# Running the sort of the edge list inside the node loop of a graph layer

### Which function is being tuned?

```python
def mlp(h):
    return jax.nn.relu(h @ w1 + b1) @ w2 + b2
row, col = src, dst
msgs = mlp(x[col])
agg = jax.ops.segment_sum(msgs, row, num_segments=x.shape[0])
h = x + mlp(x + agg)
out = (h - mean(h)) / sqrt(var(h) + 1e-5)        # over the 256 features
```

### What does the change do?

Only levels 1 to 4 of the sort stay ahead of the node loop. The other 110 steps are cut into shares of six (the first two) and then mostly three steps, and VectorE does one share at the end of each of its iterations -1 to 36. TensorE turns the keys at the head of one of its iterations when a phase of the sort is done. Up to iteration STAGE the low part of the nodes' columns is computed by Pool. Pool's fetches and the finishing of the lists begin after the sort, so the 196 tiles are fetched in the remaining groups, sometimes two in a group. In all groups but the last two ScalarE normalizes two of the four row tiles, where it was one, and Pool the others. The diff, cut to its core:

```diff
+        SHARE, EARLY = 3, {-1: 6, 0: 6, 1: 3}
+        steps_of = [5 + 6 + 7 + 8] + [n for level in range(9, 16) for n in (level - 8, 8)]
+        shares, phase_end = {}, []
+        turn = -1
+        for q, steps in enumerate(steps_of):
+            first = 0
+            while first < steps:
+                count = EARLY.get(turn, SHARE)
+                if steps - first <= count + 1:
+                    count = steps - first
+                shares[turn] = (q, first, count)
+                first += count
+                turn += 1
+            phase_end.append(turn - 1)
+        turn_after = {end + 1: q for q, end in enumerate(phase_end[:-1])}
+        SORTED = turn
+        STAGE = SORTED + 2
+        COLS = SORTED + 10
+        BY_POOL = STAGE
+        def tiles_by(g):
+            return max(0, min(ET, -(-(g - STAGE) * ET // (NG - STAGE))))
+        fetched_at = [min(g for g in range(NG + 3) if tiles_by(g) >= J * (i + 1)) for i in range(EG)]
...
-            return J if m >= NG - 2 else 1
+            return J if m >= NG - 2 else 2
...
-                if s == 17:
+                if s == COLS:
+                    sp.wait_ge(k_src, 1)
+                    sp.dma_start(prev_col[1:Q, :], src_qf[0:Q - 1, QE - 1:QE]).then_inc(k_cols, 16)
+                    sp.dma_start(next_col[0:Q - 1, :], src_qf[1:Q, 0:1]).then_inc(k_cols, 16)
+                if s == COLS + 12:
...
-                i = (s - 11) // 4
-                if s >= 11 and (s - 11) % 4 == 0 and i < EG:
+                if s - 8 in fetched_at:
+                    i = fetched_at.index(s - 8)
...
-            pool.wait_ge(s_indices, 1)
             for g in range(NG + 3):
-                if g < ET:
-                    fetch_source(g)
+                if g == STAGE + 1:
+                    pool.wait_ge(s_indices, 1)
+                for t in range(tiles_by(g - 1), tiles_by(g)):
+                    fetch_source(t)
+                j = g + 1
+                if 2 <= j < BY_POOL:
+                    if j == 2:
+                        pool.wait_ge(n_low, 2)
+                    pool.wait_ge(n_high, j + 1)
+                    pool.wait_ge(n_layer1, KD * (j - 1))
+                    pool.tensor_tensor(xtl[:, j % 2, :, :], xtt[:, j % NT, :, :], xth[:, j % 3, :, :].bitcast(F32),
+                                       ALU.subtract).then_inc(n_low, 1)
...
-                if g < ET:
-                    find_dst(g)
+                for t in range(tiles_by(g - 1), tiles_by(g)):
+                    find_dst(t)
...
+            def turn_keys(q):
+                pe.wait_ge(k_phase, q + 1)
                 for h in range(HALVES):
-                    last = pe.transpose(turned_ps[:, h * P:(h + 1) * P], keys[:, 0, h * P:(h + 1) * P], ident[:])
+                    if q % 2 == 0:
+                        last = pe.transpose(turned_ps[:, h * P:(h + 1) * P], keys[:, 0, h * P:(h + 1) * P], ident[:])
+                    else:
+                        last = pe.transpose(keys_ps[:, h * P:(h + 1) * P],
+                                            turned[:, steps_of[q] % 2, h * P:(h + 1) * P], ident[:])
                 last.then_inc(k_turned, 1)
-                pe.wait_ge(k_back, at)
-                for h in range(HALVES):
-                    last = pe.transpose(keys_ps[:, h * P:(h + 1) * P], turned[:, (level - 8) % 2, h * P:(h + 1) * P], ident[:])
-                last.then_inc(k_turned, 1)
             for g in range(NG + 1):
+                if g in turn_after:
+                    turn_keys(turn_after[g])
...
                 if g == 1:
+                    pe.wait_ge(s_split2, 1)
+                if g == STAGE:
+                    pe.wait_ge(k_edges, 1)
                     pe.wait_ge(k_src, 1)
...
-            for level in range(1, 9):
+            for level in range(1, 5):
...
+            dve.wait_ge(s_weights, 16 * 4)
+            dve.tensor_copy(ones[:], onesf[:])
+            then(dve.tensor_copy(w1h[:], w1f[:]))
+            dve.tensor_tensor(w1l[:], w1f[:], w1h[:].bitcast(F32), ALU.subtract).then_inc(s_split, 1)
+            def split_second():
+                dve.tensor_copy(w2h[:], w2f[:])
+                dve.tensor_copy(b2parts[:], b2zero[:])
+                then(dve.tensor_copy(b2high[:], b2row[:]))
+                dve.tensor_copy(b2parts[0:1, :], b2row[0:1, :])
+                dve.tensor_tensor(b2parts[32:33, :], b2row[32:33, :], b2high[32:33, :].bitcast(F32), ALU.subtract)
+                dve.tensor_tensor(w2l[:], w2f[:], w2h[:].bitcast(F32), ALU.subtract).then_inc(s_split2, 1)
...
+            levels_5_to_8 = [(level, at) for level in range(5, 9) for at in range(level)]
+            def sort_share(g):
+                q, first, count = shares[g]
+                for at in range(first, first + count):
+                    if q == 0:
+                        level, step = levels_5_to_8[at]
+                        to, source = keys[:, at % 2, :], keys[:, 1 - at % 2, :]
+                        if step == 0:
+                            then(exchange_mirrored(to, source, 1 << level))
+                        else:
+                            then(exchange(to, source, 1 << (level - 1 - step), False))
+                    elif q % 2 == 0:
+                        then(exchange(keys[:, at % 2, :], keys[:, 1 - at % 2, :], 1 << (7 - at), False))
+                    else:
+                        then(exchange(turned[:, 1 - at % 2, :], turned[:, at % 2, :], 1 << (steps_of[q] - 1 - at),
+                                      False))
+                if first + count == steps_of[q]:
+                    if q % 2 == 0 and q < len(steps_of) - 1:
+                        level = 9 + q // 2
+                        dve.tensor_scalar(keys[:, 0, :], keys[:, 1, :], sign[:, level - 8:level - 7], None,
+                                          ALU.mult).then_inc(k_phase, 1)
+                    elif q % 2:
+                        dve.sem_inc(k_phase, 1)
+            def copy_turned(q):
+                dve.wait_ge(k_turned, q + 1)
+                if q % 2 == 0:
+                    then(dve.tensor_copy(turned[:, 0, :], turned_ps))
+                else:
+                    then(dve.tensor_copy(keys[:, 1, :], keys_ps))
...
             def finish_lists(g):
-                if g == 1:
+                sorted_keys = keys[:, 1, :].bitcast(I32)
+                if g == SORTED:
+                    dve.tensor_single_scalar(edge_i[:], sorted_keys, (1 << NUMBER) - 1, ALU.bitwise_and)
+                    then(dve.tensor_single_scalar(code[:], sorted_keys, NUMBER, ALU.logical_shift_right))
+                    dve.tensor_copy(edge_qf[:], edge_i[:]).then_inc(k_edges, 1)
+                if g == SORTED + 1:
+                    then(dve.tensor_scalar(high[:], code[:], float(1 << 16), float(-OVER), ALU.is_ge, ALU.mult))
+                    dve.scalar_tensor_tensor(src_qf[:], high[:], float(-LIFT), code[:], ALU.add,
+                                             ALU.add).then_inc(k_src, 1)
+                if g == STAGE:
...
-            for g in range(1, NG + 3):
+            for g in range(-1, NG + 3):
...
-                if j < NG:
+                if j < 2 or BY_POOL <= j < NG:
+                    if j == BY_POOL:
+                        dve.wait_ge(n_low, BY_POOL)
                     low_x(j)
+                if g == -1:
+                    split_second()
+                if g in turn_after:
+                    copy_turned(turn_after[g])
                 finish_lists(g)
...
                     row_stats(m, n_y, n_stats, n_mv)
+                if g in shares:
+                    sort_share(g)
```

More of the change, by code:

```diff
@@ L113, in gnn_kernel @@
         s_split2 = sem("s_split2")
-        k_ops, k_rows, k_turned, k_back = sem("k_ops"), sem("k_rows"), sem("k_turned"), sem("k_back")
+        k_ops, k_phase, k_turned, k_edges = sem("k_ops"), sem("k_phase"), sem("k_turned"), sem("k_edges")
         k_src, k_cols, k_same, k_out, k_last = (sem(n) for n in ("k_src", "k_cols", "k_same", "k_out", "k_last"))
@@ L182, in _ @@
                 load_node(s)
-            sp.wait_ge(k_src, 1)
-            sp.dma_start(prev_col[1:Q, :], src_qf[0:Q - 1, QE - 1:QE]).then_inc(k_cols, 16)
-            sp.dma_start(next_col[0:Q - 1, :], src_qf[1:Q, 0:1]).then_inc(k_cols, 16)
             def load_edge(i):
@@ L371, in _ @@
                     last.then_inc(k_turned, 1)
-                    pe.wait_ge(s_split2, 1)
-                if g == 12:
+                if g == COLS + 5:
                     pe.wait_ge(k_out, 1)
@@ L536, in _ @@
                     now = 1 - now
+            assert now == 1
             def noted(ins):
@@ L617, in finish_lists @@
                     last.then_inc(s_indices, 1)
-                if g == 6:
+                if g == COLS - 2:
                     dve.wait_ge(k_src, 1)
                     dve.tensor_tensor(same_q[0:Q, 1:QE], src_qf[0:Q, 1:QE], src_qf[0:Q, 0:QE - 1], ALU.is_equal)
-                if g == 7:
+                if g == COLS:
```

(4 more changed lines are left out.)

### What did one profiled run look like?

One profiled execution on the slowest core, in us unless ns is written; L12 is line 12 of the kernel. 1 busy time (PEld: TensorE's weight loads), 2 busy tenths in 40 slices (PEclk: granted clock), 3 DMA queues, 4 the chain that ended last, 5 costly groups with the idle time before them and its releaser, 6 DMA issues.

```text
span 1813.1 us, 32159 instructions
## 1 busy us (share of the span) xinstructions
PE 1625.0 (90%) x10618; PEld 1472.4 (81%) x10618; DVE 1578.1 (87%) x3634; ACT 1257.4 (69%) x1821; POOL 1302.7 (72%) x1773
## 2 busy tenths in 40 slices
PE   0299999999999999999999999999688888878883
PEld 0189999999999999999999999999588877767773
DVE  8889888888888888888888888888599988888893
ACT  0088888888888888888888888888356555555553
POOL 0067777777777777777777777777678888888886
PEclk9999999999999999999999999999799999999997
DMA  4099999999999999999999999998755555555531
GB/s 156 0 323 389 386 392 388 390 391 388 385 389 389 389 388 390 387 388 387 389 386 390 388 391 385 391 388 328 266 184 186 183 172 170 181 167 182 169 114 67
DMA packets 169533, 551.84 MB, mean 304 GB/s; under 512 B 31002, under 2 KB 31338, under 8 KB 169368
## 3 DMA queue, kind: packets, MB, share of 16 engines
q1 hardware_dynamic: 134872, 475.46, 69.3%
q0 software_dynamic: 34496, 74.32, 12.7%
HBM read 295.93 MB, written 256.64 MB: 305 GB/s over the span
## 4 chain that ended last, share of the span: by engine, by line
PE 69%; POOL 16%; DVE 6%; issue 5%; DMA 2%; ACT 1%; POOLq 0%; DVEq 0%
PE out_ps L331 32%; PE hid_ps L322 31%; POOL out_dram L298 8%; PE out_ps L329 5%; POOL md L311 4%; POOL xtt L311 3%; DVE keys L501 2%; POOL spacer L282 2%; DMA out_dram<-ys,out_idx 1%; ACT ys L478 1%; DVE turned L501 1%; DVE xtl L698 0%; DVE xtt L712 0%; PE hid_ps L338 0%; ACT hh L473 0%
## 5 line engine op out<-in xcount | busy, mean ns | idle before, releaser
L271 POOL TENSOR_SCALAR ys<-ys,rstd,shift 128x256 f32<-128x256 f32 x582 | 492.6, 854 | 225.9 <-DVE shift L653 225.9
L331 PE MATMUL out_ps<-w2l,hh 128*128 128x256 f32 x1960 | 555.8, 284 | 0.0
L331 PE MATMUL out_ps<-w2h,hl 128*128 128x256 f32 x1960 | 554.7, 283 | 0.0
L331 PE MATMUL out_ps<-w2h,hh 128*128 128x256 f32 x1960 | 554.0, 283 | 0.0
L322 PE MATMUL hid_ps<-xth,w1h 128*128 128x512 f32 x980 | 388.0, 396 | 2.9 <-DVE hl L718 2.9
L322 PE MATMUL hid_ps<-xth,w1l 128*128 128x512 f32 x980 | 389.7, 398 | 0.0
L322 PE MATMUL hid_ps<-xtl,w1h 128*128 128x512 f32 x980 | 389.0, 397 | 0.0
L331 PEld LDWEIGHTS out_ps<-w2h,hh 128*128 128x128 f32 x1960 | 374.4, 191 | 4.8
L331 PEld LDWEIGHTS out_ps<-w2h,hl 128*128 128x128 f32 x1960 | 374.5, 191 | 0.0
L331 PEld LDWEIGHTS out_ps<-w2l,hh 128*128 128x128 f32 x1960 | 373.7, 191 | 0.0
L433 ACT ACTIVATE hid_ps<-hid_ps,b1c 128x512 f32<-128x512 f32 x392 | 259.6, 662 | 148.6 <-PE hid_ps L322 148.6
(11 more groups left out here) (94 smaller groups left out, 2310.4 us busy)
## 6 DMA issues: line engine op xcount, KB each, us to landing
xtt<-in_xt_dram SPq DMA_DIRECT2D x196, 512.0 KB, 9.2
messages<-ms SPq DMA_DIRECT2D x196, 512.0 KB, 7.3
xs<-in_x_dram SPq DMA_DIRECT2D x195, 512.0 KB, 6.5
out_dram<-ys SPq DMA_DIRECT2D x195, 512.0 KB, 7.9
sources<-xg SPq DMA_DIRECT2D x49, 512.0 KB, 8.7
xs<-sources SPq DMA_DIRECT2D x49, 512.0 KB, 3.8
same<-same_row SPq DMA_DIRECT2D x49, 256.0 KB, 4.0
xg<-in_x_dram,read_idx POOLq DMA_INDIRECT x196
```

The costliest lines, as they stand in the source:

```text
L271: last = pool.tensor_scalar(ys[:, m % NY, j, :], ys[:, m % NY, j, :], rstd[:, m % 3, j:j + 1], shift[:, m % 3, j:j + 1], ALU.mult, ALU.add)
L331: done = nc.tensor.matmul(out_ps[:, j, :], v[:, n, k, j * P:(j + 1) * P], w[:, k, :], start=False, stop=(at == len(parts) - 1))
```

### How fast was the old version?

| what | value |
|---|---|
| measured time, median of 3 | 1815.18 us |
| time of the profiled execution | 1815.05 us |
| span of the profiled execution | 1813.1 us |
| TensorE (PE) busy over the span | 90% |
| VectorE (DVE) busy | 87% |
| ScalarE (ACT) busy | 69% |
| Pool busy | 72% |
| from 400 to 800 us: PE, DVE, ACT, Pool busy | 399.90, 355.29, 328.29, 293.00 us |
| from 400 to 800 us: DMA | 388 GB/s |

### What happened to the run time?

New time over old: 0.9956, so close to no change.

The changed kernel takes 1806.66 us (1805.00 to 1809.08, 5 runs) against 1815.06 us for the kernel before in the same runs: the ratio is 0.9956, with a 95% interval of 0.9942 to 0.9971. It is faster by 8.4 us (0.4%), and not by the 44 us that were forecast. The span of the profiled execution is 1803.9 us. First the page of the kernel after: span, busy shares, and TensorE's busy tenths in 40 slices of 45 us.

A forecast was written before the change was run, and what follows sets the result against it. The prediction took TensorE as never idle once layer 2 starts, at 6.08 us a node group. Its sum was 1815 - 67 (earlier start) + 10 (key rotations) + 10 (TensorE's waits) + 3 (later groups) = 1771 us, between 1752 and 1800.

The forecast's parts named there:

- The start: Ahead of the first layer 2: starting the node loop after level 4 takes about 67 us from the path.
- VectorE's part of a group: First 37 groups: 5.4 us, less a 1.23 us subtraction, plus three steps (1.6 us); near 6.3 us in 14 groups.
- The turns of the keys: First 37 groups: TensorE rotates keys 14 times at 0.70 us, 10 us; its waits for them cost 10 us more.
- Pool's rate: First 37 groups: 0.856 us per 256 columns, so 3.4 us for 1024; 5.1 us with two normalizations, which fits.
- The prediction's rival: First 37 groups: Pool's subtraction takes 6.8 us, a group 8.5 us; 90 us lost, near 1838 us; slower 0.07.
- The later groups: After the first 37 groups: 1.25 fetches each and a second ScalarE normalization fit in 6.1 us, perhaps 3 us lost.

### Why was the prediction wrong?

The prediction was 1771 us, in a range of 1752 to 1800; the measured time is 1806.66 us. The direction was right, and the gain a fifth of what was forecast.

**The main cause.** The low part of the nodes' columns is a subtraction that the change moved from VectorE to Pool, and Pool's subtraction holds up VectorE's sort steps. It takes 2.40 us and begins 1.2 us after VectorE hands Pool the shift for the normalization, while VectorE still does the row statistics (1.8 us); so the first step of the sort meets it in every group. That pair takes up to 2.2 us instead of 0.5, and VectorE, not TensorE, sets the pace of the stage that holds the sort: 7.52 us a group in the mean of 36, where the kernel before takes 6.10 us, 51 us in all. They eat most of the 61 us that the earlier start gains. With the same subtraction started only when the group's sort steps are done, so that it meets VectorE instructions that read one operand from PSUM, the kernel takes 1755.9 us, 51 us less than the changed kernel, and a group 6.25 us. With only half the columns subtracted, Pool's instruction was 1.10 us shorter, the group 1.12 us shorter and the time 1766.7 us. With the subtraction back on VectorE the time is 1782.6 us.

The Trainium skill, "SBUF — State Buffer", section "Who interferes with whom", says: "A DVE instruction with two SBUF inputs contends with a GpSimd instruction that reads SBUF". By the Trainium skill, "SBUF — State Buffer", section "SBUF: two separate sides", whichever of the two starts first keeps the shared ports for its whole instruction and the other stands still. This case's trace agrees: a step of 0.28 us took up to 2.04 us beside Pool's subtraction (100 to 200 us), while VectorE's instructions with at most one SBUF operand kept their times: 414 ns for the statistics beside Pool's normalization, 0.38 us for four aggregates beside its subtraction, and 1.22 us for the two with an operand in PSUM, when the subtraction ran beside them. That the count of SBUF operands makes the difference is not shown by a run of its own here: none changed the operands of a sort step.

**The start.** The prediction took about 67 us from the path, with the first product of the second layer near 25 us: it came at 29.3 us, a gain of 63 us. The missing 4 us are the same wait: two pairs of the first shares of the sort took 2.63 and 2.53 us. With the subtraction timed later that product began at 25.7 us. About 2 us more went behind that product: TensorE had been idle for 5.57 us before it, its granted clock was 0.50 from 29 to 34 us, and the first residual addition came 6.8 us behind it. With the subtraction timed later TensorE had no such wait, its clock was 0.50 ahead of that product, from 22 to 25 us, and 1.00 from 26 us on, and the addition came 4.5 us behind it.

**The step that failed: VectorE's part of a group.** The prediction took VectorE's 5.4 us, took away the subtraction, added three steps at 0.53 us and came out at no more than 6.3 us, in the groups with rotated keys. It treated an instruction handed to Pool as one that costs VectorE nothing, and put nothing for a wait between the two engines; the wait made the group 7.52 us. Without it the sum was right: 5.4 - 1.2 + 1.6 = 5.8 us, and with the subtraction timed later VectorE was busy for 92.84 of 100 us, about 16 groups of 5.8 us, while TensorE was busy for 99.46 us.

**The turns of the keys.** The prediction put 10 us for the rotations of the keys on TensorE and 10 us for its waits on VectorE, which was too much. With the subtraction timed later, from 30 to 300 us, the 28 transposes took 5.6 us busy, 0.4 us a pair instead of 0.70, and TensorE waited 1.0 us for them. In all, 1813.3 - 67 + x = 1755.9 gives x = 10 us given back, where 23 had been put.

**Pool's rate.** The prediction put 3.4 us for Pool's subtraction, from a mean of 856 ns for 256 columns of the normalization; it takes 2.40 us. The mean hid two cases, and it was a sign of the same conflict in the kernel before. One line of that trace (600 to 700 us, ns min/median/max) and its timeline:

```profile
L271 POOL TENSOR_SCALAR ys<-ys,rstd,shift x51: 546/551/1474, 598.5 to 698.4; 128x256 f32<-128x256 f32 x51
```

```profile
610.54 1.23 DVE L547 TENSOR_TENSOR xtl<-xtt,xth 128x1024 fp32r<-128x1024 f32 x1
610.73 2.55 POOL L271 TENSOR_SCALAR ys<-ys,rstd,shift 128x256 f32<-128x256 f32 x3 [1.15 <-DVE shift L653]
```

Two of three normalizations took 0.55 us, and the one that began beside VectorE's subtraction took 1.47 us. There Pool waited and had time for it; in the changed kernel VectorE waited and had none. The prediction's rival, that Pool subtracts at half that rate and sets the pace itself (1838 us), named the right engine and the wrong mechanism: Pool was fast enough, and from 100 to 200 us it was busy for only 45.12 us.

**The later groups.** The prediction put 3 us for their larger load; they still take 6.08 us, with 1.25 fetches and a second normalization on ScalarE.

### What carries over to other kernels?

In this kernel work moved from VectorE to Pool wasn't free for VectorE where its own instructions read two operands from SBUF and Pool's read SBUF too (a step of 0.28 us took up to 2.04 us): ask what runs beside it, and time it beside instructions that read PSUM or one operand. Here one semaphore that started Pool's subtraction behind the sort steps, with no work moved, was worth 51 us. A group whose maximum is some multiples of its minimum (546 and 1474 ns) deserves a look at the timeline before its mean is used as a rate.

### What did the runs show of the hardware?

- The wait lies inside the instruction's duration: VectorE counts as busy (96.43 of 100 us), and the list of waits from 100 to 200 us has none of VectorE for Pool. The durations of the step (mean 578 against 281 ns), in the chain and the timeline too, show it.
- The one that starts first isn't disturbed: Pool's subtraction takes 2.40 us beside waiting steps and 2.44 us beside VectorE's instructions with one operand in PSUM. When VectorE's subtraction started first, in the kernel before and with the subtraction back on VectorE, it kept its 1.23 us and Pool's normalization grew to as much as 1.47 us.
- Pool's float32 subtraction took 2.40 us for 1024 columns and 1.29 us for 512; VectorE's took 1.22 us for 1024.
